# Two masked softmaxes in a graph kernel: one minimum against a table in place of a product and a sum, and another order of the beginning

## The edit

The scores stay in PSUM. VectorE takes the minimum of each score and an entry of a table `top`, which is very large where the score is to stay and -2^57 where it is to be masked; the copy to SBUF, the product and the sum go. The table is made with one operation from the integer adjacency for each of the two softmaxes. In the beginning x is loaded first, ScalarE makes the first masks, some padded constants come from the host, the bias sums are made by TensorE, the operations on weights are put in another order between those on the scores, and the splitting of the three second-layer weights moves into turn 0. Ten products of constants stand ahead of TensorE's first load.

```diff
 # sync
+            load(Turn(0, 0))
             for c in range(C):
                 sp.dma_start(w12s[:, c], w12[c]).then_inc(w12_in[c], 16)
                 if c == 0:
-                    load(Turn(0, 0))
+                    load_adj(Turn(0, 0))
...
 # gpsimd
             norm0(Turn(0, 0))
-            low_h(Turn(0, 0))
+            rest_of_constants()
             hT_arrived(Turn(0, 0))
             for c in range(C):
                 join_hT(c)
+            low_h(Turn(0, 0))
             norm0(Turn(0, 1))
-            pool.wait_ge(v_bias, 2)
+            low_h(Turn(0, 1))
+            pool.wait_ge(s_bias, 1)
...
 # scalar: turn
                 if more:
                     cast_adj(n)
                     copy_tT(n, 0)
+                if isinstance(t.it, int) and t.index == 0:
+                    act.wait_ge(v_scale[2], 4)
+                    for k, name in enumerate(("WadjT", "WrevT", "WselfT")):
+                        high_weight(name, w1s[:, k], w1_in[k], 2 + k, s_W1_hi)
...
                 if more:
                     copy_drow(n)
-                    copy_scores(n)
...
 # scalar: beginning
+            act.wait_ge(consts_ready, 3)
+            nc.scalar.activation(table[:], minus_half[:, 0:1], ACT.Copy)
+            first_masks()
             norm0(first)
...
-            copy_scores(first)
+            copy_tT(first, 1)
+            copy_tT(first, 2)
+            norm0(Turn(0, 1))
+            high_h(Turn(0, 1))
+            exp_scores(first)
+            exp_fusion(first)
             act.wait_ge(v_scale[1], 6)
+            high_product("W34T", W34_bank, W34_full, 1, s_W34_hi)
             high_weight("W3T", W3s, w34_in[2], 1, s_W3_hi)
...
 # vector: masks
-                nc.vector.tensor_copy(adj_f, adj_n[:, t.par, :, 0]).then_inc(v_adj, 1)
-                dve.wait_ge(v_adj, t.count(5, 1))
-                nc.vector.tensor_scalar(mask[:, TILES:], adj_f, -1.0, 1.0, ALU.mult, ALU.add).then_inc(v_adj, 1)
-                nc.vector.tensor_scalar(neg[:, 0:TILES], adj_f, -1.0, BIG, ALU.add, ALU.mult).then_inc(v_adj, 1)
-                nc.vector.tensor_scalar(neg[:, TILES:], adj_f, -BIG, None, ALU.mult).then_inc(v_adj, 1)
+                nc.vector.tensor_copy(mask[:], adj_i).then_inc(v_adj, 1)
+                nc.vector.tensor_scalar(top[:, 0:TILES], adj_i, -1.0 / FAR, BIG * FAR, ALU.add, ALU.mult).then_inc(v_adj, 1)
+                nc.vector.tensor_scalar(top[:, TILES:], adj_i, 1.0 / NEAR - 1.0, -BIG * NEAR, ALU.add,
+                                        ALU.mult).then_inc(v_adj, 1)
...
 # vector: shift_scores
-                dve.wait_ge(s_sc, t.count(1, 1))
+                scores = ps(J_ATT, TILES * N).rearrange("p (t j) -> p t j", t=TILES)
+                dve.wait_ge(att_full, t.count(1, 1))
                 nc.vector.tensor_tensor(a[:].rearrange("p (m t) j -> p m t j", m=2),
-                                        sc[:].unsqueeze(1).broadcast_to([P, 2, TILES, N]),
-                                        mask[:].rearrange("p (m t) j -> p m t j", m=2), ALU.mult).then_inc(v_a, 1)
-                dve.wait_ge(v_a, t.count(3, 1))
-                nc.vector.tensor_tensor(a[:], a[:], neg[:], ALU.add).then_inc(v_a, 1)
-                dve.wait_ge(v_a, t.count(3, 2))
+                                        scores.unsqueeze(1).broadcast_to([P, 2, TILES, N]),
+                                        top[:].rearrange("p (m t) j -> p m t j", m=2), ALU.min).then_inc(v_a, 1)
+                dve.wait_ge(v_a, t.count(2, 1))
                 nc.vector.tensor_reduce(amax[:], a[:], AX.X, ALU.max).then_inc(v_f, 1)
...
 # vector: turn (start: turn 0 only)
+                if start:
+                    down_scales()
+                    mean_scales(t)
+                    low_weight("WadjT", w1s[:, 0], 2, (s_W1_hi, 1), v_W1_lo)
                 residual0(t, 0)
...
+                if start:
+                    low_weight("WrevT", w1s[:, 1], 3, (s_W1_hi, 2), v_W1_lo)
                 residual0(t, 3)
...
+                if start:
+                    rank_rows()
+                    low_weight("WselfT", w1s[:, 2], 4, (s_W1_hi, 3), v_W1_lo)
                 for k in range(C):
                     split_agg(t, k)
...
 # vector: beginning, from the scores on (after)
+            for k in range(3):
+                dve.wait_ge(w1_in[k], 16)
+                absmax(mx[:, 2, k:k + 1], w1s[:, k], AX.XY, v_mx)
+                if k == 0:
+                    norm0_shift(Turn(0, 1))
             largest(1)
+            dve.wait_ge(consts_ready, 4)
             shift_scores(first)
+            weights(first)
+            off_edge_weights(first)
             at_least_tiny(1)
...
             fusion(first)
...
+            largest(2)
             low_product("W34T", W34_bank, 1, s_W34_hi, v_W34_lo)
...
             split_fa(first, J_AT, s_af_hi, slice(P, 2 * P), v_af_lo)
...
+            low_weight("W3T", W3s, 1, (s_W3_hi, 1), v_W3_lo)
             turns(dve, turn, turn)
...
 # tensor: turn
                 if more:
-                    pe.wait_ge(s_sc, n.count(1, 1))
+                    pe.wait_ge(v_a, n.count(2, 1))
                 for k in range(C, 2 * C):
                     agg_job(t, k)
...
 # tensor: beginning
+            pe.wait_ge(ident_ready, 2)
+            pe.wait_ge(ones_ready, 1)
+            for k in range(10):
+                nc.tensor.matmul(bank[7][:, 0:P], ones[:], ones[:], start=True, stop=True)
...
-            pe.wait_ge(v_W34_lo, 3)
             fT_job(first)
```

More of the change, by code:

```diff
@@ L54 @@
 ATT_SCALE = 1.0 / (28.0 * H_SCALE * H_SCALE)
-BIG = 1e9 / ATT_SCALE
+BIG = 2.0 ** 57
+FAR, NEAR = 2.0 ** 60, 2.0 ** 24
 LO = 32
@@ L177, in build @@
         spacer = sb("spacer", [P, 1])
+        table = sb("table", [P, 1])
+        minus_big = sb("minus_big", [P, 1])
+        near_big = sb("near_big", [P, 1])
         adj_n = sb("adj_n", [P, 2, TILES, 2, N], I32)
         adj_l = sb("adj_l", [P, TILES, 2 * P], I32)
-        mask = sb("mask", [P, 2 * TILES, N])
-        neg = sb("neg", [P, 2 * TILES, N])
+        mask = sb("mask", [P, TILES, N])
+        top = sb("top", [P, 2 * TILES, N])
         edges = sb("edges", [P, TILES, N])
@@ L312, in build, with mxT_bank, mall_bank @@
         G_bank = [bank[k][:, 0:D] for k in (0, 1, 2)]
-        W34_bank = [bank[k][:, 0:D] for k in (0, 1, 4)]
+        W34_bank = [bank[k][:, 0:D] for k in (4, 6, 2)]
         bias_bank = bank[7][:, 0:D]
[L315 to L321, removed]
+        rows_bank = bank[2][0:64, 0:D]
+        def mxT_bank(k):
+            return bank[(3, 3, 5)[k]][:, 0:P]
+        def mall_bank(k):
+            return bank[(3, 3, 5)[k]][:, P:P + 4]
         b1W2_bank = bank[7][:, 0:C]
@@ L362, in _ @@
                 if c == 0:
-                    load(Turn(0, 0))
-            sp.dma_start(col[:], cols).then_inc(col_in, 16)
-            load_adj(Turn(0, 0))
+                    load_adj(Turn(0, 0))
+            sp.dma_start(b1c[:], cols).then_inc(col_in, 16)
             load_lay(Turn(0, 0))
[L367 to L370, removed]
+            for k in range(2):
+                sp.dma_start((W4T, W3n)[k], w34[k]).then_inc(w34_in[k], 16)
             load(Turn(0, 1))
@@ L373, in _ @@
                 sp.dma_start(w1s[:, k], w1[k]).then_inc(w1_in[k], 16)
-            sp.dma_start(WrTs[:], wr).then_inc(r_in, 16)
-            sp.dma_start(rows_b[:], rows_in).then_inc(r_in, 16)
+            for to, v in ((b3m, b3), (b34, b4)):
+                sp.dma_start(to[:], v).then_inc(b3_in, 16)
+            sp.dma_start(W3s, w34[2]).then_inc(w34_in[2], 16)
+            for to, v in ((WrTs, wr), (relL, rel), (rows_b, rows_in)):
+                sp.dma_start(to[:], v).then_inc(r_in, 16)
             load_adj(Turn(0, 1))
@@ L443, in _, with rest_of_constants @@
             nc.gpsimd.memset(ones[:], 1.0).then_inc(ones_ready, 1)
[L444 to L451, removed]
+            nc.gpsimd.memset(minus_big[:], -BIG).then_inc(consts_ready, 1)
+            nc.gpsimd.memset(near_big[:], BIG * NEAR - BIG).then_inc(consts_ready, 1)
+            def rest_of_constants():
+                nc.gpsimd.memset(rank[:].bitcast(F32), 0.0).then_inc(rank_zeros, 1)
+                nc.gpsimd.memset(An[:], 0.0).then_inc(consts_ready, 1)
+                nc.gpsimd.memset(sel[:], 0.0).then_inc(zeros_ready, 1)
+                pool.wait_ge(zeros_ready, 3)
+                for k in range(2):
+                    nc.gpsimd.memset(sel[:, k].rearrange("p (a b) -> p a b", b=LO)[:, 0:2, k:k + 3:2],
+                                     0.5).then_inc(sel_ready, 1)
             def rstd_of(t, ready, signal, ln, part):
@@ L560, in copy_drow, with first_masks @@
                                      scale=row_scale[:]).then_inc(s_drow, 1)
+            def first_masks():
+                adj_i = adj_n[:, 0, :, 0]
+                act.wait_ge(nat_in[0], 16)
+                nc.scalar.activation(mask[:], adj_i, ACT.Copy).then_inc(s_mask, 1)
```

(241 more changed lines are left out.)

51 lines of the change are left out of this document (14 added, 37 removed).

## The computation

```python
h = maximum(layernorm(x), 0)
q, k = h @ W1.T + b1, h @ W2.T + b2
att = einsum('bnd,bmd->bnm', q, k) / 28
dia = softmax(where(adj == 0, -1e9, att))           # on the edges
prior = softmax(where(adj == 0, -1e9, 6.0 * adj))   # 1 / degree on the edges
fusion = softmax(where(adj == 0, -1e9, dia * prior))
noself = softmax(where(adj == 1, -1e9, att))        # off the edges
g1 = (fusion @ h) @ W3.T + b3
x = x + g1 + (noself @ g1) @ W4.T + b4
h = maximum(layernorm(x), 0)
out = x + (adj @ (h @ Wadj.T + badj)) / deg + (adj.T @ (h @ Wrev.T + brev)) / rdeg + h @ Wself.T + bself
out = out + (relation terms, of low rank in deg and rdeg)
```

## Baseline

| what | us |
|---|---|
| median of 3 runs (lowest, highest) | 814.9 (814.69, 815.11) |
| the profiled execution's own time | 815.7 |
| its span | 813.7 |
| TensorE busy (share of the span) | 740.2 (91%) |
| VectorE busy | 662.4 (81%) |
| ScalarE busy | 359.1 (44%) |
| GpSimd busy | 264.9 (33%) |
| mean granted TensorE clock, full speed being 1 | 0.979 |

### Its profile

How to read it: one execution, slowest core, us unless ns; L and a number is a source line. 1 busy time by engine, 2 the same in 40 slices (tenths; PEclk the granted TensorE clock), 3 DMA queues, 4 the chain that set the end, 5 groups by cost and what they waited for, 6 DMA issues and landing times.

```text
span 813.7 us, 15860 instructions
## 1 busy us (share of the span) xinstructions
PE 740.2 (91%) x5669; PEld 467.9 (58%) x5669; DVE 662.4 (81%) x1498; ACT 359.1 (44%) x590; POOL 264.9 (33%) x273
## 2 busy tenths in 40 slices
PE   6849898989989898998989899998989999898978
PEld 4434565656556565655656565665656566565645
DVE  5688978888797888889797888979788897977754
ACT  4353536343453635345363534436363443635230
POOL 1332515143351505225160523525051342504010
PEclk8959999999999999999999999999999999999989
DMA  9524463635445373544537354443735354443131
GB/s 335 136 52 114 91 173 78 163 84 133 109 95 157 77 181 74 125 119 90 145 77 192 76 121 114 98 134 77 193 77 130 102 112 121 86 107 78 41 77 40
DMA packets 157083, 93.29 MB, mean 115 GB/s; under 512 B 102208, under 2 KB 151680, under 8 KB 157056
## 3 DMA queue, kind: packets, MB, share of 16 engines
q1 hardware_dynamic: 157056, 92.93, 47.0%
HBM read 30.77 MB, written 12.58 MB: 53 GB/s over the span
## 4 chain that ended last, share of the span: by engine, by line
issue 57%; POOL 25%; PE 10%; DVE 5%; ACT 1%; DMA 1%; POOLq 0%; SPq 0%; DVEq 0%
POOL x L473 9%; PE bank L1048 7%; POOL hn L465 6%; POOL hT L484 5%; POOL rstd L455 5%; PE bank L1121 1%; PE bank L1240 1%; DVE x L744 1%; DVE yz_lo L857 1%; DVE st L747 1%; DVE st L689 0%; DVE nmr L757 0%; DMA x<-in_w 0%; ACT hn L540 0%; ACT yz_hi L625 0%
## 5 line engine op out<-in xcount | busy, mean ns | idle before, releaser
L455 POOL TENSOR_TENSOR rstd<-ve,minus_half 128x1 f32<-128x1 f32 (+1 forms) x80 | 66.7, 834 | 472.9 <-DVE ve L752 417.5
L569 ACT ACTIVATE h2n<-x,nmr,rstd 128x384 f16<-128x384 f32 x64 | 45.2, 707 | 175.9 <-DVE nmr L757 175.9
L1121 PE MATMUL bank<-WselfT_hi,h2Tp 128*128 128x384 f16 x384 | 101.9, 327 | 0.0
L1048 PE MATMUL bank<-hTp,G_hi 128*128 128x512 f16 x288 | 87.7, 387 | 1.9 <-DMA hTp<-hn 1.9
L473 POOL TENSOR_TENSOR x<-xin,bias 128x384 f32<-128x384 f32 x64 | 82.9, 1323 | 5.4 <-DVE bias L1007 5.4
L1048 PE MATMUL bank<-WadjT_hi,yz_hi 128*128 128x384 f16 x192 | 63.3, 330 | 19.3 <-DVE yz_lo L857 19.3
L757 DVE SCALAR_TENSOR_TENSOR nmr<-mv,rstd 128x1 f32<-128x1 f32 x64 | 53.4, 835 | 29.1 <-POOL rstd L455 29.1
L465 POOL TENSOR_TENSOR hn<-h,hn 128x384 f16<-128x384 f32 x64 | 59.1, 955 | 41.4 <-ACT hn L540 41.4
L857 DVE SCALAR_TENSOR_TENSOR yz_lo<-bank,yz_hi 128x512 f16<-128x512 f32 x96 | 60.3, 684 | 14.8 <-ACT yz_hi L625 14.8
L849 DVE SCALAR_TENSOR_TENSOR yz_lo<-bank,yz_hi 128x512 f16<-128x512 f32 x96 | 58.9, 683 | 9.6 <-ACT yz_hi L609 9.6
L1048 PE MATMUL bank<-WadjT_hi,yz_lo 128*128 128x384 f16 x192 | 63.2, 329 | 0.0
(11 more groups left out here) (164 smaller groups left out, 1731.7 us busy)
## 6 DMA issues: line engine op xcount, KB each, us to landing
xin<-in_x SPq DMA_DIRECT2D x16, 768.0 KB, 4.6
h_parts<-hn SPq DMA_DIRECT2D x64, 192.0 KB, 3.5
h_parts<-h2n SPq DMA_DIRECT2D x128, 96.0 KB, 2.3
out<-x SPq DMA_DIRECT2D x64, 192.0 KB, 2.6
adj_l<-in_adj_lay SPq DMA_DIRECT2D x32, 256.0 KB, 3.9
adj_n<-in_adj_nat SPq DMA_DIRECT2D x16, 256.0 KB, 3.9
w1s<-in_w SPq DMA_DIRECT2D x3, 576.0 KB, 12.8
x<-in_w SPq DMA_DIRECT2D x3, 384.0 KB, 5.4
```

Source lines behind the costliest of these rows:

```text
L455: nc.gpsimd.tensor_tensor(rstd[:, ln, part], ve[:, ln, part], minus_half[:, part], ALU.pow).then_inc(signal, 1)
L569: nc.scalar.activation(h2n[:, i, 0], x1[:, t.par, i], ACT.Relu, bias=nmr[:, 1, i:i + 1], scale=rstd[:, 1, i:i + 1]).then_inc(s_h2_hi, 1)
L1048: last = nc.tensor.matmul(to, lhsT, rhs, start=(k == 0), stop=(k == len(products) - 1))
L1121: last = nc.tensor.matmul(ps(J_SELF[i], D), lhsT, rhs, start=False, stop=(k == len(g) - 1))
```

## A guess before measuring

TensorE was taken to set the pace in the repeated turns, which got no gain; the gain lay in the beginning. 814.9 - 11.5 + 2.5 - 1.0 = 804.9 us, between 799 and 811.5.

## Timing with the edit

The kernel now needs 3.5% more time.

The changed kernel takes 843.7 us (median of 4 runs, 841.84 to 844.96) beside 815.0 us before: a ratio of 1.0347, 95% interval 1.0324 to 1.037. It is 28.7 us slower, where 10 us less was predicted. The profiled execution's span is 841.8 us, before 813.7.

A forecast was written before the change was run, and what follows sets the result against it.

The forecast's parts named there:

- TensorE sets the pace of the repeated turns by three waits: Repeated turns: TensorE waits 2.7 us a turn on aggregation split's first half, copies of t, placing of h2; none through scores.
- The sum that VectorE drops: Scores on VectorE: sum put at 0.69 us in the beginning, 1.03 us in a turn; dropping it only fills waiting time.
- TensorE's new wait for the minimum costs nothing: Aggregation's second half: the minimum stands right behind the split releasing 18 products, 2.9 us, ahead of that half.
- The 15 repetitions are given nothing: Repeated turns: the dropped copy, sum and mask operation fill waiting time, so no gain is counted there.
- a minimum that comes late in every turn: Slower case, chance 0.09: a microsecond more for the aggregation's second half, 15 times, gives 819.9 us.
- Turn 0 starts its products 11.5 us earlier: Beginning: first mask to turn 0's products takes about 14 us in place of 25.5, as weight work moves away.
- the 14 forecast: Beginning, mask to first product: about 12 us of the chain's own work plus some 2 us of scale work.
- Turn 0 gets work that costs 2.5 us, less 1.0 us for a transpose: Turn 0: low splits, rank rows and ScalarE work put 2.5 us on the path; earlier transpose of h saves 1.0.

## Review

### Why the prediction was wrong

The main cause of the 28.7 us by which the changed kernel is slower is the place of VectorE's loop in its instruction stream. On balance the change took 15 instructions out of what stands ahead of the loop: its head moved from instruction 335 to 320. At 320 each of the five jumps back leaves VectorE without an instruction for about 7 us (34.6 us in all). With 15 one-column writes to an unused tile put in front of the changed kernel's loop and nothing else changed, the gaps are gone and the kernel takes 810.4 us instead of 843.7; with 241 such writes in front of the old kernel's loop, which puts it 256 beyond 320, the old kernel has the same five gaps and takes 848.7 us (one run), 816.3 without them.

That instructions are loaded again is what the instruction queue's packets say: 10 before, 36 after, 11 with the 15 writes, 37 with the 241. The 26 more packets are 0.21 MB, 42 KB for each jump. Two of them, 16 KB, come inside each gap, and VectorE goes on 1.9 to 2.0 us behind the start of the second. By the Trainium skill, "Runtime: NRT & Kernel Launch", section "Instruction fetch mechanics", the instruction memory is refilled in blocks of 16 KiB or 256 instructions, holds two of them for most engines, and a taken branch to a place outside these two has to wait for a transfer. The runs agree: in each gap 16 KB arrive before VectorE goes on, and a loop of 283 or 290 instructions, shorter than two such blocks, stalls at 320 and at 576 and does not at 335. That it stalls where it touches a third block is the reading that fits; no run placed the loop between 320 and 335. Nor do the runs show that the effect repeats every 256 instructions: 320 and 576 are also both multiples of 64, so a shorter period, or an alignment of the head, would fit the three places too.

Step by step:

- *TensorE sets the pace of the repeated turns by three waits, 2.7 us a turn, none of which goes through the scores, so the shorter scores give nothing there.* Right, wherever the loop started at 335: in the kernel before with only the new masking put in, these waits are 16.5 us in six turns, 16.4 before, and the time is the same. The sum that VectorE drops was put at 1.03 us a turn; that is the mean of 0.69 us in the beginning and 1.37 us in a turn, and in a turn it takes 1.37 us. As it was given no worth, nothing hung on it.
- *TensorE's new wait for the minimum costs nothing.* Right: from 200 to 500 us no wait on it appears among those of TensorE.
- *The 15 repetitions are given nothing.* This is the step that failed. It was drawn from what each operation waits for in the old trace, and the jump back at the end of the loop got no term at all; in that trace VectorE waited 0.8 us there. It cost 33.8 us over the five jumps. No wait of the old trace showed it; that the head of the loop moves with every instruction put in or taken out ahead of it could be read from the diff.
- *The one way to be slower that was named is a minimum that comes late in every turn, 819.9 us.* Wrong mechanism, and too small: the loss is at five jumps and not in every turn.
- *Turn 0 starts its products 11.5 us earlier.* Mis-sized: 7.7 us (49.10 for 56.79). The mask started 1.6 us earlier, better than said, but from there to the first product it takes 19.4 us, not the 14 forecast. The exponential waits behind the half of the next h on ScalarE, which waits 3.8 us for the placing of h and lets the exponential begin only at 34.53 us, though its input is there at 31.8: 2.7 us. And the products for the bias, now on TensorE, stand from 43.74 us ahead of the product that ends the chain; it starts at 46.50 us, though its last input was copied at 44.6: up to 1.9 us.
- *Turn 0 gets work that costs 2.5 us, less 1.0 us for a transpose that it no longer waits for.* About right, 1.5 us in all forecast: from its first product to the splits of turn 1 it took 53.4 us (110.14 - 56.79) and takes 55.6 us (104.69 - 49.10), 2.2 us more. The place of it is the last low half and the rows in VectorE's list, ahead of the first half of the aggregation split. In the changed kernel, VectorE and then TensorE:

```profile
77.08 2.04 DVE L907 SCALAR_TENSOR_TENSOR WselfT_lo<-w1s,up,WselfT_hi 128x1152 f16<-128x1152 f32 x1
79.04 1.87 DVE L871 SCALAR_TENSOR_TENSOR yz_lo<-bank,yz_hi 128x512 f16<-128x512 f32 x3
```

```profile
81.05 0.48 PE L1062 MATMUL bank<-WadjT_hi,yz_hi 128*128 128x384 f16 x1 [4.63 <-DVE yz_lo L871]
```

  The same wait of TensorE was 1.21 us in turn 0 before.

So the beginning gave 5.5 us instead of 10, and the loop took 33.8. Without the loop's cost the change is worth 0.6% (0.994, 0.9918 to 0.9961); 810.4 us, with the loop back at 335, lies 5.5 us above the forecast of 804.9 us, which is near the 4.5 us by which the beginning was over-estimated.

### What to carry to other kernels

An edit ahead of a hardware loop moves the loop. For VectorE's loop here, of 283 to 290 instructions, its place decided whether a jump back was free (0.8 us of ordinary wait) or left the engine idle for 7 us. So count the instructions of each engine up to its loop before and after an edit; where a trace of the new place shows the gap, a few instructions without effect ahead of the loop, in idle time, can put it back (15 of them took the changed kernel from 843.7 to 810.4 us). In a trace the sign is idle time at the loop's head that ends on "issue", together with more packets on the instruction queue: look for both before blaming the operation that follows.

### What the runs showed of the hardware that was not expected

- A loop of 283 or 290 instructions on VectorE can stall at its own head: 6.8 to 7.0 us a jump, in two kernels with different contents. In each gap of the changed kernel two instruction packets of 8 KB arrive, the second 4.3 to 4.6 us behind the first, and the engine goes on 1.9 to 2.0 us behind the start of the second.
- Behind the first gap, after 4.7 us without work and half a microsecond of products at full clock, TensorE ran at the lower of its clock levels (0.51 granted) for 3.4 us, so the stall of another engine cost it about 1.7 us more than the wait.
- 241 one-column writes put into VectorE's beginning moved turn 0 by 0.9 us only: most of them fell into waits, of which VectorE had 17 us in the first 62 us before and 12 us with the writes.
- In the repeated turns VectorE's subtraction of the maximum, which was not changed, went from 0.69 to 1.08 us when the sum ahead of it (1.37 us) was gone, so the scores' four operations of 3.4 us became three of 2.4 us. No run looked into why.
